# A gap behind each chunk of w_up, held loads, unused products and split last sums in a ternary feed-forward kernel

## The chip, the cores and the metric

The kernel runs on the 8 cores of one Trainium2 chip. Each core takes 1024 of the 8192 rows of the input and has its own copy of all weights; the cores do not talk to each other. The metric is the device time of the slowest core, in microseconds (us); lower is better.

## What is computed

A state-space layer with a residual and a layernorm, then a feed-forward layer with a residual and a layernorm. The three feed-forward matrices (each 64 MB in float32) are rounded to the three values -s, 0 and s, where s is the mean of the absolute values of the whole matrix. No element of a matrix can be rounded before all of that matrix has been read once.

```python
def ternary_quant(w):
    scale = jnp.mean(jnp.abs(w)) + EPS
    q = jnp.clip(jnp.round(w / scale), -1.0, 1.0) * scale
    return w + jax.lax.stop_gradient(q - w)
...
x = _layernorm(x + _L0_attn_ref(x, ...))
wu, wg, wd = ternary_quant(W_up), ternary_quant(W_gate), ternary_quant(W_down)
up = jnp.einsum('bsd,ed->bse', x, wu)
gate = jnp.einsum('bsd,ed->bse', x, wg)
hidden = jax.nn.silu(up) * gate
x = _layernorm(x + jnp.einsum('bse,de->bsd', hidden, wd))
```

## The kernel before

Each matrix lies in HBM as 64 chunks of 1 MB (128 rows of 8 KB, one row per partition), back to back. The program has three stages that matter here.

**First pass over w_up.** SyncE (SP) issues loads of chunks into eight buffers, `slot[0]` to `slot[7]`, in the order of `sum_chunk`, and the eight 1 MB tiles of u in between; a load waits until the sum of the chunk that was in its buffer eight loads earlier is done. VectorE (DVE) and ScalarE (ACT) sum the absolute values of the chunks into columns of `acc_u`, each taking about half of them (`vec` and `sca`, `w_sum`). The last chunk (chunk 7) comes in four quarters of 256 KB on `slot[7]`, each with a semaphore of its own, `d_l[0]` to `d_l[3]` (L227 to L229): packets of 2 KB instead of 8 KB. ACT sums quarters 0 and 2 (L505 to L508), DVE quarters 1 and 3 (L663 to L665). Meanwhile TensorE (PE), GpSimd (POOL), ACT and DVE compute the first layer for the eight tiles of rows, and PE leaves its result, transposed and in bf16, in `s_fm`.

**The total and the first rounding.** PE waits for all sums, `v_st` and `a_wst` (L392, L393), and multiplies `acc_u` (68 columns) with a matrix of ones (L394), DVE adds the 68 columns up (L678), and `threshold` makes the three constants from the sum (L669 to L673). DVE then rounds chunk 0 in four pieces (256, 256, 512 and 1024 columns) with two instructions each (`quant`, L685 and L688), and PE starts on a piece as soon as it is there. Chunks 0 to 7 are still in the buffers `slot`; all later ones are loaded a second time.

**The matmuls.** PE works through 64 chunks of w_up, 64 of w_gate (L418, 32 matmuls of 512 columns for each chunk) and 64 of w_down (L427). ACT applies silu to the products of w_up (L545) and, between those, sums the chunks of w_gate and then of w_down (`chunk_sum`, L519), which it loads for itself (`load_sum`, L511). PSUM has four buffers for products, so PE's chunk n waits for silu n - 4.

**Queues around the change.** SP's queue holds the loads of the first pass, the four quarters, and right behind them the second loads of w_up (L241) into the three buffers `stq`; the first three (chunks 8, 9 and 10) wait only for first-layer work that ended long before. ACT's queue: the last sums, then the loads of w_gate chunks 0 and 1 for its own sums (L511), then a wait until tiles 7 and 6 of the first layer's result are stored (`d_st[7]`, `d_st[6]`), since the loads of w_gate chunks 2 and 3 go into those buffers, then two sums, then silu 0. POOL issues these two stores (L289) once the thresholds are there (`v_h`). DVE's queue: the last sums, the thresholds, the roundings. PE's queue: the total, then the matmuls.

Of the kernel before, what the change touches and what calls it, by code (L numbers as in the profile page):

```python
# [7 lines left out]
F32, BF16 = mybir.dt.float32, mybir.dt.bfloat16  # L8
AF = mybir.ActivationFunctionType
AXX = mybir.AxisListType.X  # L10
# [7 lines left out]
EC = 64  # L18
CH = 2048
# [4 lines left out]
def build_core():  # L24
    nc = bass.Bass("TRN2", target_bir_lowering=False, dynamic_dma_scratch_size=8192)
# [4 lines left out]
    wcb_in = nc.dram_tensor("w_c_rank_b_state", [128, 256], F32, kind="ExternalInput").ap()  # L30
    wcm_in = nc.dram_tensor("w_c_model", [128, D // 2], F32, kind="ExternalInput").ap()
    dvec_in = nc.dram_tensor("d_vec", [1, D], F32, kind="ExternalInput").ap()
    wu_in = nc.dram_tensor("w_up", [EC, 128, CH], F32, kind="ExternalInput").ap()
    wg_in = nc.dram_tensor("w_gate", [EC, 128, CH], F32, kind="ExternalInput").ap()
    wd_in = nc.dram_tensor("w_down", [EC, 128, CH], F32, kind="ExternalInput").ap()
    ident_in = nc.dram_tensor("ident", [128, 128], F32, kind="ExternalInput").ap()
    out = nc.dram_tensor("out", [T, D], F32, kind="ExternalOutput").ap()
# [3 lines left out]
    EN = es.enter_context  # L41
# [9 lines left out]
    d_l = [sem(f"d_l{q}") for q in range(4)]  # L51
# [8 lines left out]
    v_st, v_red, v_h = sem("v_st"), sem("v_red"), sem("v_h")  # L60
# [3 lines left out]
    t_h, t_mm, t_bt, t_dv = sem("t_h"), sem("t_mm"), sem("t_bt"), sem("t_dv")  # L64

    a_ut, a_sq, a_sT, a_wst = sem("a_ut"), sem("a_sq"), sem("a_sT"), sem("a_wst")
# [6 lines left out]
    identb = EN(nc.sbuf_tensor("identb", [128, 128], BF16))  # L73
    ones = EN(nc.sbuf_tensor("ones", [128, 128], F32))
    hc = EN(nc.sbuf_tensor("hc", [128, 12], F32))
    acc_u = EN(nc.sbuf_tensor("acc_u", [128, 68], F32))
    acc_s = EN(nc.sbuf_tensor("acc_s", [128, 2 * EC], F32))
    accr = EN(nc.sbuf_tensor("accr", [128, 4], F32))
    bnst = EN(nc.sbuf_tensor("bnst", [128, TT * 24], F32))
# [8 lines left out]
    with ExitStack() as s:  # L88
        slot = [s.enter_context(nc.sbuf_tensor(f"slot{i}", [128, CH], F32)) for i in range(16)]
# [121 lines left out]
    with nc.Block() as block:  # L211

        @block.sync
        def _(e):
            def load_u(t):
                e.dma_start(out=slot[8 + t][:], in_=u_in[128 * t:128 * (t + 1), :]).then_inc(d_u[t], 16)

            for i in range(EC):
                if i == 1:
                    load_u(0)  # L220
                if i % 6 == 0 and 0 < i < 6 * TT:
                    load_u(i // 6)
                if i >= 8:
                    sum_waits(e, i - 8)
                if i < EC - 1:
                    e.dma_start(out=slot[i % 8][:], in_=wu_in[sum_chunk(i)]).then_inc(d_w[i % 8], 16)
            for q in range(4):  # L227
                e.dma_start(out=slot[7][:, 512 * q:512 * (q + 1)],
                            in_=wu_in[7][:, 512 * q:512 * (q + 1)]).then_inc(d_l[q], 16)  # L229
            def load_z(n):  # L230
                e.dma_start(out=zb[n][:].rearrange("p (t x) -> p t x", x=512),
                            in_=z_scr[:, :, 512 * n:512 * (n + 1)].rearrange("t p x -> p t x")).then_inc(d_z[n], 16)

            for n in stq_chunks:
                if n == RES:
                    e.wait_ge(t_y, 4 * TT)
                    e.wait_ge(t_sT, 2 * TT)
                    e.wait_ge(t_r, TT)
                if n >= RES + 3:
                    e.wait_ge(v_q, v_q_of(stq_chunks[stq_load(n) - 3]))  # L240
                e.dma_start(out=quant_src(n)[:], in_=chunk_src(n)).then_inc(d_q[stq_load(n) % 3], 16)  # L241

                if n == 133:
                    e.wait_ge(*mm_done(127))
                    load_z(0)
                if n == 140:
                    load_z(1)
                if n == 150:
                    e.wait_ge(a_st, 2 * EC)
                    load_z(2)  # L250
                if n == 181:
                    e.wait_ge(*mm_done(177))
                    load_z(3)
            for t in range(TT - 1):
                e.wait_ge(a_o, 3 * (t + 1) if t < TT - 2 else 3 * (TT - 2) + 2)
                e.wait_ge(v_o, t + 1 if t < TT - 2 else TT)
                e.dma_start(out=out[128 * t:128 * (t + 1), :], in_=ost[t][:]).then_inc(d_out, 16)
            for half in range(2):
                if half:
                    e.wait_ge(a_o, 3 * (TT - 2) + 4)  # L260
                else:
                    e.wait_ge(v_o, TT + 2)
                e.dma_start(out=out[128 * (TT - 1):128 * TT, 1024 * half:1024 * (half + 1)],
                            in_=ost[TT - 1][:, 1024 * half:1024 * (half + 1)]).then_inc(d_out, 16)
            e.wait_ge(d_out, 16 * (TT + 1))
# [27 lines left out]
        def _(e):  # L293
# [95 lines left out]
                e.matmul(into[:, 0:1], ones[:], accr[:, m:m + 1], start=True, stop=True).then_inc(t_h, 1)  # L389


            e.wait_ge(v_st, len(vec) + 3)  # L392
            e.wait_ge(a_wst, len(sca) + 3)  # L393
            e.matmul(ps_r[:, 0:68], ones[:], acc_u[:, 0:68], start=True, stop=True).then_inc(t_h, 1)  # L394
            e.wait_ge(a_sT, 2 * TT)

            for n in range(2 * EC):

# [56 lines left out]
        def _(e):  # L455
# [49 lines left out]
            for q in (0, 2):  # L505
                e.wait_ge(d_l[q], 16)
                e.activation(out=junk[:, 1024 + 256 * q:1536 + 256 * q], in_=slot[7][:, 512 * q:512 * (q + 1)],
                             func=AF.Abs, accum_out=acc_u[:, 64 + q:65 + q]).then_inc(a_wst, 1)  # L508

            def load_sum(j):  # L510
                e.dma_start(out=gate_buf[sum_buf(j)][:], in_=sum_src(j)).then_inc(d_s[sum_buf(j)], 16)  # L511
# [61 lines left out]
        def _(e):  # L573
# [82 lines left out]
            for i in range(6 * TT, EC - 2, 2):  # L656
# [2 lines left out]
            e.wait_ge(d_w[6], 16 * 8)  # L659
            e.tensor_reduce(out=acc_u[:, 62:63], in_=slot[6][:, 0:1024], axis=AXX,  # L660
                            op=ALU.add, apply_absolute_value=True).then_inc(v_st, 1)
            for q in (1, 3):
                e.wait_ge(d_l[q], 16)  # L663
                e.tensor_reduce(out=acc_u[:, 64 + q:65 + q], in_=slot[7][:, 512 * q:512 * (q + 1)], axis=AXX,  # L664
                                op=ALU.add, apply_absolute_value=True).then_inc(v_st, 1)  # L665

            def threshold(m, total):

                e.tensor_scalar(out=col(m, 1), in0=total[:, 0:1], scalar1=-2.0 ** -25, scalar2=-5e-9,  # L669
                                op0=ALU.mult, op1=ALU.add).then_inc(v_h, 1)  # L670
                e.tensor_scalar(out=col(m, 0), in0=total[:, 0:1], scalar1=2.0 ** -25, scalar2=5e-9,
                                op0=ALU.mult, op1=ALU.add).then_inc(v_h, 1)
                e.tensor_scalar(out=col(m, 2), in0=total[:, 0:1], scalar1=2.0 ** -24, scalar2=1e-8,  # L673
                                op0=ALU.mult, op1=ALU.add).then_inc(v_h, 1)
                e.wait_ge(v_h, 3 * m + 3)

            e.wait_ge(t_h, 1)
            e.tensor_reduce(out=accr[:, 0:1], in_=ps_r[:, 0:68], axis=AXX, op=ALU.add).then_inc(v_red, 1)  # L678
            e.wait_ge(v_red, 1)
            threshold(0, accr)  # L680

            def quant(n, lo=0, hi=CH):

# [136 lines left out]
```

## Time and profile before

| | |
|---|---|
| time, median of 3 runs | 1580.89 us (1580.01 to 1580.92) |
| the profiled execution's own time | 1586.83 us |
| its span, slowest core (4) | 1585.3 us (cores: 1582.6 to 1585.3) |
| PE busy | 1410.8 us, 89% |
| DVE busy | 947.0 us, 60% |
| ACT busy | 484.3 us, 31% |
| HBM read, written | 410.23 MB, 16.78 MB |
| mean granted TensorE clock | 0.944 |

PE is busy most of the span, but a busy share is an average over stages with different limits. The 40 slices of the page show the first six slices (some 240 us) with a half-busy PE and DMA engines that never rest, and then a PE that is always busy. The chain of waits says which work ended last at each point.

### The profile page before, as it was taken

What the parts mean: (1) busy time and instruction counts of PE and PEld (TensorE: products, weight loads), DVE (VectorE), ACT (ScalarE), POOL (GpSimd) and SP (SyncE); (2) the same over time, 40 slices, a digit from 0 to 9 for tenths busy, and PEclk for the clock granted to TensorE, in tenths of its full rate; (3) what the DMA queues carried; (4) which work ended last, traced back from release to release, by engine and by line L of the source; (5) the groups of instructions that cost most, each with busy time, mean ns of one, the idle gap of its engine ahead of it and who ended that gap; (6) DMA issues with size and microseconds to landing.
All of it is one profiled execution on the core that took longest, in us unless ns stands there. A gap on an engine that the chain in (4) does not pass through costs nothing.

```text
span 1585.3 us, 17181 instructions; the slowest of 8 cores (1582.6 to 1585.3 us)
## 1 busy us (share of the span) xinstructions
PE 1410.8 (89%) x6600; PEld 656.2 (41%) x6600; DVE 947.0 (60%) x725; ACT 484.3 (31%) x527; POOL 48.9 (3%) x47
## 2 busy tenths in 40 slices
PE   7333208999999999999999999999999999999997
PEld 3222103444444444444444444444444444444443
DVE  3755536555555455556776677667655755756675
ACT  2655433644444434423333333331011010000104
POOL 1222100000000000000000000000000000000000
PEclk9666558999999999999999999999999999999998
DMA  9999999999999999669999999995556644444645
GB/s 293 337 336 334 333 331 301 335 324 325 326 320 325 326 329 306 209 193 328 327 327 327 326 327 329 320 315 195 185 183 196 192 173 153 143 155 159 202 143 213
DMA packets 62738, 428.12 MB, mean 270 GB/s; under 512 B 6577, under 2 KB 6833, under 8 KB 11969
## 3 DMA queue, kind: packets, MB, share of 16 engines
q1 hardware_dynamic: 42464, 283.13, 54.1%
q10 hardware_dynamic: 19042, 135.51, 26.1%
q0 software_dynamic: 1152, 8.39, 1.3%
q8 instruction: 53, 0.87, 0.2%
q14 instruction: 27, 0.22, 0.0%
HBM read 410.23 MB, written 16.78 MB: 269 GB/s over the span
## 4 chain that ended last, share of the span: by engine, by line
PE 86%; DMA 10%; DVE 1%; issue 1%; ACT 1%; SPq 0%; ACTq 0%; DVEq 0%
PE ps L418 56%; PE ps L427 28%; DMA slot<-w_up 6%; DMA slot<-u 3%; PE ps_u L358 1%; DMA dv_s<-d_vec 1%; ACT slot L469 1%; PE ps_u L299 0%; PE ps_f L329 0%; PE ps_r L369 0%; DVE bnst L637 0%; DVE acc_u L620 0%; DVE slot L633 0%; PE ps_s L343 0%; PE ps_y L382 0%
## 5 line engine op out<-in xcount | busy, mean ns | idle before, releaser
L418 PE MATMUL ps<-s_fm,tern 128*128 128x512 bf16 x4096 | 886.3, 380 | 1.9 <-DVE tern L688 1.9
L418 PEld LDWEIGHTS ps<-s_fm,tern 128*128 128x128 bf16 x4096 | 401.2, 98 | 486.1 <-issue 4.6
L685 DVE TENSOR_SCALAR tern<-stq,hc 128x2048 bf16<-128x2048 f32 x178 | 229.0, 1286 | 450.5 <-PE ps L418 245.0
L688 DVE SCALAR_TENSOR_TENSOR tern<-stq,hc,tern 128x2048 bf16<-128x2048 f32 x178 | 418.6, 2352 | 18.6
L427 PE MATMUL ps<-tern,hid 128*128 128x512 bf16 x1920 | 414.7, 379 | 0.0
L519 ACT ACTIVATE sts<-sts 128x2048 f32<-128x2048 f32 x96 | 183.4, 1910 | 324.6 <-DMA sts<-w_down 262.7
L427 PEld LDWEIGHTS ps<-tern,hid 128*128 128x128 bf16 x1920 | 187.8, 98 | 226.8 <-issue 0.5
L559 ACT ACTIVATE z<-z,nmr,rstd 128x512 f32<-128x512 f32 x32 | 23.0, 800 | 390.6 <-DMA z<-z_scr 390.6
L545 ACT ACTIVATE hid<-ps,hc 128x1024 bf16<-128x1024 f32 x64 | 71.1, 1114 | 142.1 <-PE ps L418 129.2
L358 PE MATMUL ps_u<-ident_s,slot 128*128 128x128 f32 x128 | 30.6, 420 | 79.8 <-DMA slot<-u 75.0
L469 ACT ACTIVATE slot<-slot 128x2048 f32<-128x2048 f32 x37 | 70.5, 1911 | 56.8 <-DMA slot<-w_up 56.8
L726 DVE SCALAR_TENSOR_TENSOR hid<-ps,hc,hid 128x1024 bf16<-128x1024 f32 x64 | 81.8, 1279 | 0.0
L519 ACT ACTIVATE slot<-slot 128x2048 f32<-128x2048 f32 x30 | 57.2, 1908 | 47.4 <-DMA slot<-w_gate 45.5
L620 DVE TENSOR_REDUCE acc_u<-slot 128x1 f32<-128x2048 f32 x22 | 50.2, 2282 | 28.2 <-DMA slot<-w_up 28.1
L358 PEld LDWEIGHTS ps_u<-ident_s,slot 128*128 128x128 f32 x128 | 24.4, 220 | 87.0 <-issue 86.4
L394 PE MATMUL ps_r<-acc_u,ones 128*128 128x68 f32 x2 | 0.7, 436 | 54.6 <-DVE acc_u L664 54.6
L280 POOL TENSOR_TENSOR slot<-slot,dvb 128x512 f32<-128x512 f32 x32 | 39.6, 1268 | 108.6 <-PE ps_u L358 108.6
L628 DVE CAST rb<-ps_r 64x128 bf16<-64x128 f32 x8 | 2.3, 283 | 52.7 <-PE ps_r L369 52.7
L427 PE MATMUL ps<-ternx,hid 128*128 128x512 bf16 x128 | 27.8, 379 | 0.0
L694 DVE SCALAR_TENSOR_TENSOR z<-ps,hc,z 128x512 f32<-128x512 f32 x32 | 22.1, 745 | 6.9 <-PE ps L427 6.9
L487 ACT CAST ufm<-ps_u 128x512 bf16<-128x512 f32 x32 | 18.6, 585 | 24.2 <-PE ps_u L358 24.1
L633 DVE TENSOR_TENSOR slot<-slot,ps_y 128x512 f32<-128x512 f32 x32 | 20.7, 684 | 8.0 <-PE ps_y L382 6.7
(88 smaller groups left out, 325.1 us busy)
## 6 DMA issues: line engine op xcount, KB each, us to landing
sts<-w_down ACTq DMA_DIRECT2D x64, 1024.0 KB, 10.1
stq<-w_down SPq DMA_DIRECT2D x64, 1024.0 KB, 5.9
slot<-w_up SPq DMA_DIRECT2D x63, 1024.0 KB, 23.7
stq<-w_gate SPq DMA_DIRECT2D x62, 1024.0 KB, 10.2
stq<-w_up SPq DMA_DIRECT2D x56, 1024.0 KB, 15.2
sts<-w_gate ACTq DMA_DIRECT2D x34, 1024.0 KB, 20.1
slot<-w_gate ACTq DMA_DIRECT2D x30, 1024.0 KB, 24.1
slot<-u SPq DMA_DIRECT2D x8, 1024.0 KB, 28.3
```

Of the source, the lines that this page charges most:

```text
L280: e.tensor_tensor(out=slot[8 + t][:, 512 * q:512 * (q + 1)], in0=slot[8 + t][:, 512 * q:512 * (q + 1)], in1=dvb[:, 512 * q:512 * (q + 1)], ...
L358: tp = e.transpose(ps_u[k % 2][:, 128 * j:128 * (j + 1)], slot[8 + t][:, 128 * c:128 * (c + 1)], ident[:])
L418: mm = e.matmul(pp[:, 512 * h:512 * (h + 1)], tern[n % 3][:, 128 * c:128 * (c + 1)], s_fm[:, T * c + 512 * h:T * c + 512 * (h + 1)], start ...
L427: mm = e.matmul(ps[t // 2][:, 512 * (t % 2):512 * (t % 2 + 1)], hid[:, T * (4 * g + k) + 128 * t:T * (4 * g + k) + 128 * (t + 1)], tern_of ...
L469: e.activation(out=(w if i < EC - RES else junk)[:], in_=w[:], func=AF.Abs, accum_out=acc_u[:, i:i + 1]).then_inc(a_wst, 1)
L519: e.activation(out=hid[:, T * (EC - 2):T * EC] if EC - 2 <= j < EC else w[:], in_=w[:], func=AF.Abs, accum_out=acc_s[:, j:j + 1]).then_inc ...
L545: e.activation(out=hid[:, T * n:T * (n + 1)], in_=ps[n % 4][:], func=AF.Silu, scale=col(0, 2)).then_inc(a_silu, 1)
L559: e.activation(out=zb[b][:, 512 * t:512 * (t + 1)], in_=zb[b][:, 512 * t:512 * (t + 1)], func=AF.Identity, scale=rstd1[:, t:t + 1], bias=n ...
L620: e.tensor_reduce(out=acc_u[:, i:i + 1], in_=slot[i % 8][:], axis=AXX, op=ALU.add, apply_absolute_value=True).then_inc(v_st, 1)
L685: e.tensor_scalar(out=dst[:, lo:hi], in0=src[:, lo:hi], scalar1=col(m, 1), scalar2=None, op0=ALU.is_lt).then_inc(v_qa, 1)
L688: e.scalar_tensor_tensor(out=dst[:, lo:hi], in0=src[:, lo:hi], scalar=col(m, 0), in1=dst[:, lo:hi], op0=ALU.is_gt, op1=ALU.subtract).then_ ...
L726: e.scalar_tensor_tensor(out=hid[:, T * i:T * (i + 1)], in0=ps[i % 4][:], scalar=col(1, 2), in1=hid[:, T * i:T * (i + 1)], op0=ALU.mult, o ...
```

## The change

It has five parts.

1. w_up is laid out with 136 rows for each chunk, of which 128 are used: 64 KB of zeros lie behind each 1 MB. The data read, the size of the rows and the number of packets stay.
2. SP waits for all sums of w_up before it issues the second loads of w_up (chunks 8, 9 and 10).
3. The last quarter is shared: DVE sums 256 of its columns, ACT the other 256, into a new column 68 of `acc_u`.
4. The total is put together differently. DVE adds up columns 0 to 63 ahead of time (`accr`), and PE adds six products of one column each (`accr` and columns 64 to 68) in PSUM, each as soon as its sum is there. DVE's addition behind the product is gone; `threshold` reads PSUM.
5. PE computes products that nobody reads: 8 once the first quarter has landed, and 6 behind the total (`keep_awake`).

```diff
-    wu_in = nc.dram_tensor("w_up", [EC, 128, CH], F32, kind="ExternalInput").ap()
+    wu_in = nc.dram_tensor("w_up", [EC, 136, CH], F32, kind="ExternalInput").ap()[:, 0:128, :]
...
-    acc_u = EN(nc.sbuf_tensor("acc_u", [128, 68], F32))
+    acc_u = EN(nc.sbuf_tensor("acc_u", [128, 69], F32))
...
                 if n == RES:
+                    e.wait_ge(v_st, len(vec) + 3)
+                    e.wait_ge(a_wst, len(sca) + 4)
                     e.wait_ge(t_y, 4 * TT)
                     e.wait_ge(t_sT, 2 * TT)
                     e.wait_ge(t_r, TT)
...
-            e.wait_ge(v_st, len(vec) + 3)
-            e.wait_ge(a_wst, len(sca) + 3)
-            e.matmul(ps_r[:, 0:68], ones[:], acc_u[:, 0:68], start=True, stop=True).then_inc(t_h, 1)
             e.wait_ge(a_sT, 2 * TT)
+
+            def keep_awake(k):
+                for i in range(k):
+                    e.matmul(ps[3][:, 0:512], identb[:], s_fm[:, 512 * i:512 * (i + 1)], start=True, stop=True)
+
+            e.wait_ge(d_l[0], 16)
+            keep_awake(8)
+            e.wait_ge(v_red, 1)
+            e.matmul(ps_r[:, 0:1], ones[:], accr[:, 0:1], start=True, stop=False)
+            for q in range(4):
+                if q % 2:
+                    e.wait_ge(v_st, len(vec) + 2 + q // 2)
+                else:
+                    e.wait_ge(a_wst, len(sca) + 2 + q // 2)
+                e.matmul(ps_r[:, 0:1], ones[:], acc_u[:, 64 + q:65 + q], start=False, stop=False)
+            e.wait_ge(a_wst, len(sca) + 4)
+            e.matmul(ps_r[:, 0:1], ones[:], acc_u[:, 68:69], start=False, stop=True).then_inc(t_h, 1)
+            keep_awake(6)
...
+            e.wait_ge(d_l[3], 16)
+            e.wait_ge(a_wst, len(sca) + 1)
+            e.activation(out=junk[:, 0:256], in_=slot[7][:, 1792:2048], func=AF.Abs,
+                         accum_out=acc_u[:, 68:69]).then_inc(a_wst, 1)
...
+            e.wait_ge(v_st, len(vec) + 1)
+            e.wait_ge(a_wst, len(sca) + 1)
+            e.tensor_reduce(out=accr[:, 0:1], in_=acc_u[:, 0:64], axis=AXX, op=ALU.add).then_inc(v_red, 1)
             for q in (1, 3):
                 e.wait_ge(d_l[q], 16)
-                e.tensor_reduce(out=acc_u[:, 64 + q:65 + q], in_=slot[7][:, 512 * q:512 * (q + 1)], axis=AXX,
+                e.tensor_reduce(out=acc_u[:, 64 + q:65 + q],
+                                in_=slot[7][:, 512 * q:1024 if q == 1 else 1792], axis=AXX,
                                 op=ALU.add, apply_absolute_value=True).then_inc(v_st, 1)
...
             e.wait_ge(t_h, 1)
-            e.tensor_reduce(out=accr[:, 0:1], in_=ps_r[:, 0:68], axis=AXX, op=ALU.add).then_inc(v_red, 1)
-            e.wait_ge(v_red, 1)
-            threshold(0, accr)
+            threshold(0, ps_r)
...
-        "w_up": by_hidden(L0_ffn_W_up),
+        "w_up": np.ascontiguousarray(np.pad(by_hidden(L0_ffn_W_up), ((0, 0), (0, 8), (0, 0)))),
```

## Rows read from the trace of the kernel before

**Rows 1.** The page's 40 slices: granted TensorE clock in tenths, and GB/s moved.
```profile
PEclk9666558999999999999999999999999999999998
...
GB/s 293 337 336 334 333 331 301 335 324 325 326 320 325 326 329 306 209 193 328 327 327 327 326 327 329 320 315 195 185 183 196 192 173 153 143 155 159 202 143 213
```

**Rows 2.** Chain of waits, core 4: start us, us, what.
```profile
218.19 23.69 DMA slot<-w_up
...
245.50 437.10 PE ps L418 x2016
```

**Rows 3.** Windows, core 4: start:end, us, granted clock, DMA share, GB/s.
```profile
120.00:215.00 95.00, 0.61 1.00 335
700.00:900.00 200.00, 1.00 1.00 326
```

**Rows 4.** The same view, core 5, one microsecond of the w_down stage.
```profile
1304.00:1305.00 1.00, 1.00 1.00 418
```

**Rows 5.** DMA packets of core 4 in 225:230, 230:235, 235:240 and 240:245.
```profile
DMA packets 229, 1.58 MB, mean 317 GB/s; under 512 B 23, under 2 KB 23, under 8 KB 40
...
DMA packets 491, 1.35 MB, mean 270 GB/s; under 512 B 56, under 2 KB 56, under 8 KB 416
...
DMA packets 339, 1.69 MB, mean 338 GB/s; under 512 B 38, under 2 KB 38, under 8 KB 164
...
DMA packets 227, 1.61 MB, mean 322 GB/s; under 512 B 24, under 2 KB 24, under 8 KB 33
```

**Rows 6.** DMA queue of SP's loads, core 4, from 0 to 241.93.
```profile
q1 hardware_dynamic: 11093, 77.71, 96.6%
```

**Rows 7.** Timeline of all engines, core 4: start us, us, engine, line, instruction.
```profile
238.35 0.61 ACT L507 ACTIVATE junk<-slot 128x512 bf16<-128x512 f32 x1
...
240.62 0.63 ACT L507 ACTIVATE junk<-slot 128x512 bf16<-128x512 f32 x1 [1.57 <-DMA slot<-w_up]
240.78 1.39 ACTq L511 DMA_DIRECT2D sts<-w_gate  x2
...
241.97 0.69 DVE L664 TENSOR_REDUCE acc_u<-slot 128x1 f32<-128x512 f32 x1 [2.54 <-DMA slot<-w_up]
...
242.91 0.67 PE L394 MATMUL ps_r<-acc_u,ones 128*128 128x68 f32 x2 [54.63 <-DVE acc_u L664]
243.68 0.23 DVE L678 TENSOR_REDUCE accr<-ps_r 128x1 f32<-128x68 f32 x1 [1.03 <-PE ps_r L394]
...
244.15 0.15 DVE L673 TENSOR_SCALAR hc<-accr 128x1 f32<-128x1 f32 x1
```

**Rows 8.** Timeline of PE, core 4: eight float32 passes with their weight loads.
```profile
16.08 1.97 PE L316 MATMUL ps_r<-wcb_s,m_s 128*128 128x64 f32 x8
```

**Rows 9.** Windows of PE, core 4: PE busy (records), granted clock, DMA share, GB/s.
```profile
245.50:249.00 3.50, 3.50 (x9) 0.50 0.99 332
249.00:249.50 0.50, 0.50 (x4) 0.77 0.96 393
```

**Rows 10.** Timeline of DVE, core 4: roundings of chunks 1 and 4.
```profile
250.94 2.35 DVE L688 SCALAR_TENSOR_TENSOR tern<-slot,hc,tern 128x2048 bf16<-128x2048 f32 x1
...
261.41 1.29 DVE L685 TENSOR_SCALAR tern<-slot,hc 128x2048 bf16<-128x2048 f32 x1 [0.81 <-PE ps L418]
```

**Rows 11.** Timeline of ACT, core 4: w_gate loads, first sum, first silu.
```profile
257.60 3.43 ACTq L511 DMA_DIRECT2D slot<-w_gate  x2
261.13 1.91 ACT L519 ACTIVATE sts<-sts 128x2048 f32<-128x2048 f32 x1 [19.79 <-DMA z_scr<-slot]
...
267.50 1.11 ACT L545 ACTIVATE hid<-ps,hc 128x1024 bf16<-128x1024 f32 x1
```

**Rows 12.** DMA queues, core 4, in 245:250 and 250:255: packets, MB, share.
```profile
q10 hardware_dynamic: 195, 1.44, 82.8%
q1 hardware_dynamic: 26, 0.16, 9.1%
q0 software_dynamic: 22, 0.18, 8.5%
...
q0 software_dynamic: 214, 1.59, 77.9%
```

## The prediction, made before the changed kernel was run

> **What bounds the kernel now.** I read the 40 slices first. They show two stages: six slices at some 335 GB/s with the TensorE clock falling to 0.5, then full clock to the end [rows 1]. The chain of waits gives the reason. Up to 241.9 us it is made of loads, the last of them a w_up load that took 23.7 us from its issue; from 245.5 us it is L418 without a gap, 437 us for w_up alone [rows 2]. So whatever moves the start of PE at 245.5 moves the end by as much, as long as PE does not then stall, and every part of the change works on that start. In the windows the load stage runs at 335 GB/s with all DMA engines busy [rows 3]. They are held back by something shared: in the w_down stage, where loads are short, one microsecond ran at 418 GB/s at the same share of 1.00 [rows 4]. That is 26 GB/s for each of 16 engines, against 21 in the load stage.
>
> The sum is made against the profiled span of 1585.3 us (1.5 us less than that execution's 1586.83) and the difference is then taken over to the median of 1580.89.
>
> **Held loads (part 2).** Two rows show what they free. Up to 241.93, when the last quarter landed, SP's queue had moved 77.71 MB [rows 6]. What had to be there is 64 chunks and 8 tiles of u, 72 x 1.0486 = 75.50 MB. The other 2.21 MB are second loads that went ahead on fast engines while slow ones still fetched the last quarters. The packets say which. The quarters are 512 packets of 2 KB; taking the small ones off those under 8 KB, 17 fell in 225:230, 360 in 230:235, 126 in 235:240 and 9 in 240:245 [rows 5]. With 32 for each engine, some 12 engines were through by 235 and about four lagged, the last of them by some 7 us. If the loads are held, those four have the memory to themselves from about 234, and may go at 26 GB/s instead of 21: the last 7.9 us shrink by a fifth, -1.6 us for quarter 3; quarter 0, which lands by 238.2 (ACT starts on it at 238.35 without a wait [rows 7]), has 4.2 us of that stretch, -0.85 us. The bounds: 0, if the slow engines are slow by themselves, and 2.21 MB / 328 GB/s = -6.7 us, if all engines ended together. I take -0.85 for quarter 0 and -1.6 for quarter 3, since only the engines that lag can gain.
>
> **The total (parts 3, 4 and the first 8 products).** Before, the clock ran so: quarter 3 landed at 241.93, DVE's sum ended 242.67, PE's product 243.58, DVE's addition 243.91, the thresholds 244.30 [rows 7]. Afterwards PE is a queue in order: from quarter 0 on, 8 products of 512 columns. In the cold stretch 9 records fill 3.5 us [rows 9], and 512 columns at 1.2 GHz are 0.427 us: 3.4 us. Then six float32 products of one column. Each has two passes, and the eight passes with their weight loads took 1.97 us [rows 8]: some 0.24 us a pass, 0.475 a product. Five of them are 2.4 us, and the last ends another 0.5 + 0.2 later. From quarter 0 that is 0.1 + 3.4 + 2.4 + 0.7 = 6.6 us, and the thresholds end 0.35 us later (the addition and its wait, 0.3 us, are gone): quarter 0 + 6.95. Before, it was 244.30 - 238.2 = 6.1. So this is +0.85, and the faster sums of quarter 3 (some 0.3 us less on DVE, with the other half beside it on ACT) buy nothing, since PE is not free when they end. The bounds are 0, if the clock rises during the 8 products, and +1.5, if each small product costs 0.6. Together with -0.85 for quarter 0 the thresholds come when they came: 0. DVE's early addition of 64 columns (0.23 us, as L678) lies in a wait of 2.5 us for a quarter [rows 7] and costs nothing; if the quarters came within a microsecond of each other it would cost that much.
>
> **Clock (the unused products).** Before, chunk 0 began at 245.5 with the clock at 0.50, which rose between 249.0 and 249.5 [rows 9]. At 1.2 GHz a matmul takes 0.427 us, at 2.4 GHz 437.10 / 2016 = 0.217 [rows 2], so these 3.6 us cost half of themselves, 1.8. But DVE has the next say: chunk 1 is rounded at 250.94 + 2.35 = 253.29 [rows 10]. Chunk 1 began at 254.25 (DVE's rounding of chunk 4 at 261.41 waited for the end of chunk 1, and a chunk takes 6.94). So -1.0 us, the price down to DVE's limit. The 6 products behind the total take 1.3 us at 2.4 GHz and 2.6 cold; DVE needs some 1.3 us from the total to the first rounded piece, so when warm they are hidden, and when cold they delay chunk 0 by 1 us that DVE's limit mostly absorbs. Bounds 0 and -1.0.
>
> **Where the held loads go.** They are now issued when the last sum ends, about 2.5 us ahead of the thresholds. Behind that wait on SP stand only loads for chunks that are rounded from 289 us on; no one needs them. But they meet others. ACT's two w_gate loads, issued at 240.78 before [rows 7], now come behind ACT's last sum, some 1.5 us later, and POOL's two stores follow the thresholds. Before, SP's queue was nearly through by then: 9% in 245:250, while the w_gate loads had 83%, and the stores ran at 250 to 255 [rows 12]. ACT needs both stores: its first sum started 261.13, after a wait of 19.79 us for the second, and silu 0 ended 268.61 [rows 11]. PE's chunk 4 needs silu 0, and began at 254.25 + 3 x 6.94 = 275.1. So 6.5 us were spare, and 5.5 once PE is 1.0 us earlier. Afterwards 3.1 MB more stand beside the stores, less what moves before the thresholds, some 0.3 MB: 2.8 MB at 335 to 420 GB/s is 6.7 to 8.4 us of delay if all go ahead of the stores, some 3 if the queues share unevenly in favour of the stores. I take 7.1, the short end of the first pair, because the three queues should share, and the second loads and the stores then end together: a stall of 7.1 - 5.5 = +1.6 us at chunk 4. The bounds are 0 and, if the w_gate loads too are 1.5 us later ahead of the stores, 8.4 + 1.5 - 5.5 = +4.4. Behind it ACT takes 6.1 us for a silu and two sums, less than PE's 6.94, so it happens once.
>
> **The gap (part 1).** No row shows its cost. Packets and bytes stay. The nearest rows are the load stage, one tensor at a time, 335 GB/s, and the stage where two tensors are read at once, 326 GB/s [rows 3]: another mixture of addresses moves the rate by 2.8%. Over the 235 us of the stage that is 6.5 us either way. I take 0, because every engine still reads whole rows of 8 KB in runs of 64 KB, so that the addresses read at one time are spread as before. The Trainium skill has a rule here (DMA: Bandwidth & Descriptors, section Latency and other measured facts): copies whose partitions lie 2 MiB or more apart lose up to half of the rate, at 512 KiB they lose nothing, and a few KiB of padding cure it. By that rule the gap is worth nothing, as the partitions here lie 8 KB apart; no trace of this case varies the pitch.
>
> **Sum:** 0 (held loads and total) - 1.0 (clock) + 1.6 (stores) + 0 (gap) = +0.6 us: span 1585.9, time 1581.5. What a measurement of this kernel can tell from no change is about 0.2%, 3.2 us, and the sum is well below that.
>
> **The rivals.** *B, the gap raises the load rate.* Before, an engine reads the same 64 KB of every 1 MB; after, its share wanders by one place a chunk. If the laggards are slow because of where their share lies, they vanish: quarter 0 comes with the mean engine, at about 234, the thresholds 3.3 us earlier, and a better rate of up to 2.8% adds 6.5. With +0.6 that is -2.7 to -9.2; I take -6, 1575. For it: the laggards, and the 26 GB/s that engines can do. Against: the lag is just as well a matter of the engines' own places. The Trainium skill (HBM Reference, section Specifications (TRN2)) puts a core's share of the memory at about 358 GB/s when both cores of a pair stream, above the 335 of the trace; by that figure an estimate of the gain would be up to 15 us. *C, the gap lowers it.* Chunks of w_up no longer begin on multiples of 1 MB, and the rate falls to the 326 of the mixed stage: +6.5 + 0.6 = +7.1, 1588. It decides from 331 GB/s downwards, where 1.3% of 235 us reach 3.2. For it: rows 3 show such a drop; against: that stage also has two queues. *D, the stores come last.* The held loads and the w_gate loads all go ahead of the stores, the stall at chunk 4 is 4.4 us instead of 1.6, and the sum +3.4; with the small products at 0.6 it is +4.0. I take +3.8, 1584.7. It is slower from the point where silu 0 ends 9.7 us later against the thresholds than now. For it: the held loads are issued 3 us ahead of the stores. Against: the stores got most of the engines as soon as they were there [rows 12]. *E, the hold does nothing:* the laggards gain nothing alone; then +0.85 remains and the sum is +1.4, inside the forecast's own range, 1579 to 1584.
>
> **Chances.** Forecast (with E) 0.45, of it 0.39 within 0.2%, 0.02 faster and 0.04 slower. B 0.30: 0.27 faster, 0.03 same. C 0.12, slower. D 0.13: 0.07 slower, 0.06 same. Faster 0.29, same 0.48, slower 0.23. The range leaves out the far ends of B and C: 1574 to 1586.5.
>
> **What would show it.** Held loads: SP's queue has moved 75.5 MB when the last quarter lands, and that is 240.3 instead of 241.9. Total: the thresholds end 6.95 us behind quarter 0, with PE unbroken in between. Clock: 1.00 when L418 starts, and chunk 1 starting as DVE ends its rounding. Stores: the first w_gate sum starts about 24 us behind the thresholds instead of 16.8, and PE waits for ACT once, at chunk 4. Gap: the rate in 120:215 is 335; a rate of 345 or 326 there makes this prediction wrong on B's or C's side, as would a last quarter before 236.

## The result, and the profile after

The changed kernel takes 1587.9 us in the median (1586.4 to 1590.2), against 1580.9 before: 7.0 us more. The ratio is 1.0047, 95% interval 1.0031 to 1.0063, or 7.4 us. The forecast was 1581.5 and the range ended at 1586.5. In some executions the cores of a die show a lower clock and take longer; they are left out of all medians and ratios here.

| | trace before | before, profiled again | after |
|---|---|---|---|
| the profiled execution's own time | 1586.83 | 1581.49 | 1587.6 |
| span of the slowest core (4 in all three) | 1585.3 | 1579.9 | 1586.0 |
| GB/s in 120 to 215 us | 335 | 340 | 339 |
| thresholds done | 244.3 | 238.1 | 237.2 |
| PE starts on chunk 0 | 245.5 | 239.7 | 239.2 |
| PE ends w_up's chunk 62 | 682.6 | 677.2 | 684.5 |
| PE, from its start, for these 63 chunks | 437.1 | 437.5 | 445.3 |

The trace that the prediction rested on had a slower load stage than the kernel usually has: every other execution profiled for this case read at 338 to 343 GB/s there, on every core. So the second column is the one to compare with. Beside the first, the change seems to cost 0.8 us; beside the second, 6.1. The spans give the first sign. Kernel before, profiled again:

```profile
span 1579.9 us, 17058 instructions; the slowest of 8 cores (1576.9 to 1579.9 us)
```

Changed kernel:

```profile
span 1586.0 us, 17241 instructions; the slowest of 8 cores (1578.0 to 1586.0 us)
```

The cores, which lay within 3 us, now lie 8 us apart: something holds PE up, on some cores more than on others. The chain of waits of the changed kernel, core 4 (start us, us, what), says where:

```profile
238.57 20.49 DMA z_scr<-slot
...
295.65 23.35 DMA slot<-w_gate
...
321.60 1.12 ACT hid L566
...
322.97 361.49 PE ps L435 x1664
```

Before [rows 2] PE's matmuls were one stretch from 245.5 on. Now a store, a w_gate load and a silu stand in front of 323. The timeline of PE, core 4, shows the hole (11 chunks are 352 matmuls):

```profile
239.19 77.87 PE L435 MATMUL ps<-s_fm,tern 128*128 128x512 bf16 x352
322.97 361.49 PE L435 MATMUL ps<-s_fm,tern 128*128 128x512 bf16 x1664 [5.91 <-ACT hid L566]
```

Chunk 11 waits 5.9 us for silu 7. The other cores have the same hole at the same place, 4.1 to 5.7 us on five of them and 2.1 to 2.5 us on two.

The wait costs more than itself, for the clock falls while PE stands still. The windows of PE, core 4 (start:end, us, PE busy and its matmul records, granted clock, DMA share, GB/s), changed kernel:

```profile
321.00:323.00 2.00, 0.03 (x1) 0.50 1.04 340
323.00:327.00 4.00, 4.00 (x10) 0.50 1.01 317
```

Kernel before, profiled again:

```profile
323.00:327.00 4.00, 4.00 (x21) 1.00 0.97 305
```

The granted clock is back at 1.00 from 328 us on. At 1.00, 2016 matmuls of w_gate take 435.1 us, so the 1664 behind the hole should take 359.2; they took 361.5, 2.3 us more. The clock fell to 0.50 on the five cores that waited 4.1 to 5.7 us too; on the two that waited 2.1 and 2.5 us it stayed at 1.00. So core 4's 7.8 us more for these 63 chunks are 5.9 of waiting and 2.3 of slow clock, less 0.5 since its first 11 chunks went faster (77.9 us against some 78.3).

What made silu 7 late begins 90 us earlier, in the windows of core 4 (start:end, us, granted clock, DMA share, GB/s). Changed kernel:

```profile
120.00:215.00 95.00, 0.59 1.00 339
...
230.00:235.00 5.00, 0.50 0.45 131
235.00:240.00 5.00, 0.50 0.99 282
240.00:250.00 10.00, 0.90 1.01 332
250.00:260.00 10.00, 1.00 1.00 309
260.00:290.00 30.00, 1.00 1.00 323
```

Kernel before, profiled again:

```profile
120.00:215.00 95.00, 0.59 1.00 340
...
230.00:235.00 5.00, 0.50 1.06 388
235.00:240.00 5.00, 0.50 0.98 313
240.00:250.00 10.00, 0.77 0.98 382
250.00:260.00 10.00, 1.00 0.88 267
260.00:290.00 30.00, 1.00 0.99 319
```

While the last quarters come in, the DMA engines are now 45% busy and move 131 GB/s instead of 388. Times the widths, 230 to 290 us moves 18.17 MB after and 19.57 MB before: 1.40 MB fewer, 4.2 us at 335 GB/s. SP's queue had moved the following when the last quarter landed (packets, MB, share): 75.50 MB, exactly what had to be there, in the changed kernel,

```profile
q1 hardware_dynamic: 10800, 75.50, 95.9%
```

and in the kernel before, profiled again, 1.6 MB beyond it:

```profile
q1 hardware_dynamic: 11012, 77.11, 96.4%
```

Then everything comes at once. In 245 to 250 us, when the two stores are under way in both, the changed kernel gives the held loads (q1) 59% of the engines, the stores (q0) 43% and the w_gate loads (q10) 2%:

```profile
q1 hardware_dynamic: 117, 0.83, 58.8%
...
q0 software_dynamic: 119, 0.88, 43.1%
...
q10 hardware_dynamic: 16, 0.02, 2.0%
```

In the kernel before, profiled again, they have 5%, 63% and 29%:

```profile
q0 software_dynamic: 178, 1.29, 62.6%
q10 hardware_dynamic: 91, 0.61, 29.2%
q1 hardware_dynamic: 17, 0.11, 5.4%
```

By 290 us SP's queue has moved 78.65 MB in both, so the held loads have caught up, and the stores 2.10 MB. What is missing is all w_gate. Its queue from 0 to 290 us, changed kernel:

```profile
q10 hardware_dynamic: 2296, 13.66, 15.0%
```

Kernel before, profiled again:

```profile
q10 hardware_dynamic: 2493, 15.03, 16.2%
```

How 4 us become 11 is seen in ACT's timeline, core 4. Changed kernel: its first w_gate sum, the last two sums ahead of silu 6 and silu 7, and silus 5 to 7:

```profile
259.56 1.91 ACT L540 ACTIVATE sts<-sts 128x2048 f32<-128x2048 f32 x1 [26.17 <-DMA z_scr<-slot]
...
296.09 1.11 ACT L566 ACTIVATE hid<-ps,hc 128x1024 bf16<-128x1024 f32 x1 [0.51 <-PE ps L435]
...
306.11 1.91 ACT L540 ACTIVATE sts<-sts 128x2048 f32<-128x2048 f32 x1 [4.97 <-DMA sts<-w_gate]
...
308.63 1.11 ACT L566 ACTIVATE hid<-ps,hc 128x1024 bf16<-128x1024 f32 x1 [0.51 <-ACT sts L540]
...
319.08 1.91 ACT L540 ACTIVATE slot<-slot 128x2048 f32<-128x2048 f32 x1 [5.83 <-DMA slot<-w_gate]
...
321.60 1.11 ACT L566 ACTIVATE hid<-ps,hc 128x1024 bf16<-128x1024 f32 x1 [0.51 <-ACT slot L540]
```

Kernel before, profiled again:

```profile
255.26 1.91 ACT L519 ACTIVATE sts<-sts 128x2048 f32<-128x2048 f32 x1 [19.42 <-DMA z_scr<-slot]
...
292.07 1.11 ACT L545 ACTIVATE hid<-ps,hc 128x1024 bf16<-128x1024 f32 x1 [0.51 <-ACT slot L519]
...
300.10 1.11 ACT L545 ACTIVATE hid<-ps,hc 128x1024 bf16<-128x1024 f32 x1 [0.51 <-ACT sts L519]
...
308.14 1.91 ACT L519 ACTIVATE slot<-slot 128x2048 f32<-128x2048 f32 x1 [3.96 <-DMA slot<-w_gate]
310.66 1.11 ACT L545 ACTIVATE hid<-ps,hc 128x1024 bf16<-128x1024 f32 x1 [0.51 <-ACT slot L519]
```

ACT is 4.3 us late at its first sum and 4.0 late at silu 5; up to there it works without a wait, a silu and two sums in 6.0 us. Silu 6 is 8.5 us late and silu 7 10.9. From some 290 us on, SP's loads of w_up come round again and take 42% of the engines in 290 to 322 us in both kernels, and each sum waits for its w_gate load, up to 5.8 us. A silu with its two sums then takes 12.5 and 13.0 us after, 8.0 and 10.6 before. The missing w_gate bytes are fetched at the shared rate: in 290 to 322 us the w_gate queue moved 5.40 MB, 169 GB/s, at which 1.37 MB are 8.1 us (an estimate) and not 4.2. Had ACT kept its times, silu 7 would have ended at 311.8, 5.3 us ahead of the 317.06 at which PE gets to chunk 11. It is 10.9 us later: 10.9 - 5.3 = 5.6, and PE waited 5.9.

### The profile page after: what moved, and what is told of

Read it like the earlier page. It is cut to its first block, busy times and chain, and to the rows that moved or that the text cites. A ratio compares the mean times of both kernels' runs of the same rounds, so it can differ in the third digit from the quotient of the medians.

```text
span 1586.0 us, 17241 instructions; the slowest of 8 cores (1578.0 to 1586.0 us)
## 1 busy us (share of the span) xinstructions
PE 1421.0 (90%) x6624; PEld 661.0 (42%) x6624; DVE 946.1 (60%) x725; ACT 483.3 (30%) x529; POOL 48.6 (3%) x47
## 4 chain that ended last, share of the span: by engine, by line
PE 80%; DMA 14%; ACT 2%; DVE 2%; issue 1%; ACTq 0%; SPq 0%; POOL 0%; DVEq 0%; POOLq 0%
PE ps L435 51%; PE ps L444 28%; DMA slot<-w_up 6%; DMA slot<-u 5%; DMA slot<-w_gate 1%; DMA z_scr<-slot 1%; ACT slot L540 1%; ACT sts L540 1%; PE ps_u L360 1%; DVE acc_u L641 0%; DVE bnst L658 0%; ACT slot L486 0%; PE ps_r L371 0%; ACTq L532 0%; SPq L226 0%
## 5 line engine op out<-in xcount | busy, mean ns | idle before, releaser
L398 PE MATMUL ps<-s_fm,identb 128*128 128x512 bf16 x14 | 6.3, 626 | 46.9 <-DMA slot<-w_up 46.9
## 6 DMA issues: line engine op xcount, KB each, us to landing
sts<-w_gate ACTq DMA_DIRECT2D x34, 1024.0 KB, 13.8
```

## The experiments

Each row gives the ratio to the kernel before with its 95% interval, and the medians of the run and of the kernel before beside it.

| run | kernel | ratio | us |
|---|---|---|---|
| a1_gap | before + gap | 0.9981 (0.9955 to 1.0006) | 1580.6 / 1581.3 |
| a2_hold | before + hold | 1.0029 (1.0005 to 1.0054) | 1587.9 / 1581.3 |
| a3_total | before + parts 3 to 5 | 0.9989 (0.9960 to 1.0017) | 1581.7 / 1581.3 |
| a4_no_hold | after, no hold | 0.9984 (0.9961 to 1.0008) | 1580.7 / 1581.3 |
| b0_before | before, again | 1.0001 (0.9990 to 1.0011) | 1581.5 / 1581.4 |
| b1_spread | after, one sum a silu | 0.9988 (0.9978 to 0.9997) | 1580.1 / 1581.4 |
| b2_early_gate | after, early w_gate loads | 1.0020 (1.0009 to 1.0030) | 1584.3 / 1581.4 |
| b3_hold_one | after, one load held | 0.9992 (0.9982 to 1.0002) | 1580.4 / 1581.4 |
| c1_no_gap | after, no gap | 1.0042 (1.0027 to 1.0057) | 1587.7 / 1581.4 |
| c2_best | after, no hold, one sum a silu | 0.9994 (0.9985 to 1.0003) | 1580.4 / 1581.4 |
| c3_no_products | c2_best without products | 0.9985 (0.9976 to 0.9994) | 1578.9 / 1581.4 |
| c4_before_spread | before, one sum a silu | 1.0001 (0.9991 to 1.0011) | 1581.3 / 1581.4 |

**Which part costs the time?** The first four runs take the parts singly, or one away.

*a1_gap*: the lines of `wu_in` and `"w_up"` from the change's diff, alone.

> The kernel before with the gap behind each chunk of w_up alone. Theory 1 (the gap evens the DMA engines): the last quarter of w_up lands near 233 to 236 us instead of 241.9, SP's queue has moved close to 75.5 MB by then instead of 77.7, and PE starts about 6 us earlier; PE then stalls 3 to 6 us near chunks 10 to 14 behind w_gate sums on ACT, so the time is 1577 to 1581. Theory 2 (the hold evens them, the gap does nothing): the last quarter lands at 241 to 242 and the time is 1580 to 1582.

No difference can be told: the interval reaches 0.06% to the slow side, far from the 0.47% of the whole. *a2_hold*: the two waits alone.

```diff
                 if n == RES:
+                    e.wait_ge(v_st, len(vec) + 3)
+                    e.wait_ge(a_wst, len(sca) + 3)
                     e.wait_ge(t_y, 4 * TT)
```

> The kernel before with only the second loads of w_up held until the last sums. Theory 1 (the gap evens the engines, the hold only frees the memory for the last laggards): the last quarter lands 1 to 2 us earlier, about 240, the DMA engines stand partly idle for some 5 us around the thresholds, and about 1.3 MB of traffic is lost, which comes back as a PE stall of some 4 us by chunk 14: time 1583 to 1586. Theory 2 (the hold evens the engines): the last quarter lands near 233, PE starts 7 us earlier and stalls 6 us or more: time 1581 to 1588.

The hold alone brings the loss: 6.7 us between the medians, 4.6 us by the ratio, whose interval (0.8 to 8.5 us) is wide. On core 4 its engines are as empty in 230 to 235 us, at 37% and 141 GB/s, and its PE has the same wait (engine, line, what for: us in total, times, longest):

```profile
PE ps L420 <- ACT hid L547: 7.9, 3, 5.6
```

*a3_total*: the split sums, the six products and the unused ones, without gap and hold.

> The kernel before with the split last sums, the total in six products and the unused products; no gap, no hold. Both theories: quarters land as before; from quarter 0 to the end of the thresholds about 6.3 us instead of 6.1, since PE is a queue of 8 products and six small ones, so thresholds within 0.5 us of before; clock at 1.00 within 3 us of PE's start on chunk 0; chunk 1 starts up to 1 us earlier. Time 1580 to 1581.5, no difference that can be told.

*a4_no_hold*: the changed kernel without the two waits in `if n == RES`.

> The changed kernel without the hold of the second loads. If the hold is what costs time (DMA engines idle between 230 and 240 us, 1.3 MB not moved, 4 us at 335 GB/s), this is 3 to 6 us faster than the changed kernel: 1582 to 1585, with the PE stall at chunk 11 down from 6 us to about 2 and w_up's 63 chunks ending near 680 us. If instead the early start alone brings the stall (w_gate sums ahead of silus on ACT, starved of DMA), it stays at 5 us or more and the time at 1587 to 1589.

Both are level with before, and in a4_no_hold the 63 chunks take 435.5 to 436.8 us on every core, without a stall. With the hold put on, the loss comes; with it taken off, it goes. One core of eight in the trace of a3_total, core 3, still waits 4.2 us at the same place with no hold at all.

The bytes of w_gate tell more than the hold does. Over the 64 cores of the traces of b0_before, a1_gap to a4_no_hold, c1_no_gap, b3_hold_one (below) and the changed kernel:

| w_gate moved by 290 us | cores | us for the 63 chunks |
|---|---|---|
| 13.4 to 13.8 MB | 18, all with the full hold | 441.2 to 447.5 |
| 14.0 to 14.6 MB | 8, five of them with it | 438.6 to 443.3 |
| 14.8 to 15.8 MB | 38, one of them with it | 435.5 to 438.1 |

Core 3 of a3_total is in the middle row with 14.5 MB; why it was short stays open. *c1_no_gap*, the changed kernel with w_up laid out as before:

> The changed kernel with w_up back to back as before; hold, total and products stay. If the gap does nothing under the hold either: 341 GB/s in 120:215, a PE stall of 4 to 8 us around chunks 7 to 12 on most cores, time 1587 to 1589 like the changed kernel. If the gap takes part in the loss, this is faster, 1581 to 1585.

It is as slow as with the gap, and its load stage ran at 341 GB/s. No run shows an effect of the gap either way.

*b0_before* is the kernel before, unchanged: the trace called "profiled again" above.

> The kernel before, once more, for its trace. The runs with one part alone (hold, total) read w_up at 341 GB/s and had all quarters by 233 to 236 us, though they leave the layout as it was; the trace that the prediction rests on read at 335 and ended 6 us above the median. If that trace was merely a slow load stage, this one shows 340 to 341 GB/s in 120:215, PE's first chunk at 237 to 239 us and spans of 1576 to 1580. If every execution of the kernel before has the slow load stage, it shows 335 GB/s, PE's first chunk at 243 to 245 and spans of 1583 to 1585.

**Is it ACT's queue that turns the missing bytes into time on PE?** *b1_spread* keeps the hold and moves the second sums away from the first seven silus:

```diff
-                for _ in range(2 if n < 7 else 0 if n in (16, 24, 32, 40, 48) else 1):
+                for _ in range(2 if n in (24, 32, 40, 48) else 1):
```

> The changed kernel, hold included, with ACT's second w_gate sum beside each of the first seven silus moved to later silus (24, 32, 40 and 48) and the five left-out ones put back. Theory queue (the traffic that the hold loses costs time only because silus stand behind w_gate sums in ACT's queue): no PE stall at chunks 10 to 14, PE's chunk 63 starts near 675 us, time 1579.5 to 1581.5, 6 to 8 us faster than the changed kernel. Rival (the second loads of w_up themselves or the stores are late): stall and time as in the changed kernel, 1587 to 1589.

The loss is gone. The first silu ran at 265.88, as late as in the changed kernel (265.93), but silu 7 at 295.13 instead of 321.60: PE waits 1.1 us in all, at chunk 4:

```profile
PE ps L435 <- ACT hid L566: 1.1, 1, 1.1
```

*c4_before_spread*, the same line in the kernel before, asks if this gain is one of its own.

> The kernel before with the early second w_gate sums moved to silus 24, 32, 40 and 48, nothing else. On most cores of the kernel before PE does not stall between 240 and 680 us, so at most the 1 to 2.5 us that one core in eight loses: 1580 to 1581.5, a ratio of 0.999 to 1.000. If it is 5 us or more faster, the queue order cost the kernel before as well.

It is not: without the hold there is hardly a stall to remove (2.5 us on one core of eight in b0_before). The edit of b1_spread both takes the silus out from behind the sums and lets the sums, and so the w_gate loads, come later; the run does not part these two.

**Is it the emptiness, and can it be filled?** *b2_early_gate* lets ACT issue its first two w_gate loads ahead of its last sums of w_up:

```diff
+            e.wait_ge(p_z, 4 * TT)
+            e.wait_ge(t_r, TT)
+            load_sum(0)
+            load_sum(1)
             e.wait_ge(d_w[6], 16 * 8)
             e.wait_ge(a_wst, len(sca))
...
-            e.wait_ge(p_z, 4 * TT)
-            e.wait_ge(t_r, TT)
-            load_sum(0)
-            load_sum(1)
```

> The changed kernel, hold included, with ACT's loads of the first two w_gate chunks issued ahead of its last sums, so that something stands behind the last quarters. Theory idle (the cost is the DMA time left empty around the total): 230:235 moves 1.5 MB or more instead of 0.5 to 0.7, the stall at chunk 11 falls from 6 to 0 to 3 us, time 1581 to 1584. Rival (the cost is the pile of second loads beside the two stores, whatever moved before): first w_gate sum still at 258 to 260 us, time 1586 to 1588.

The engines were full in 230 to 235 us, but the hole only moved to 235 to 240, and 2.9 us of the loss stay, since now the quarters are late: the thresholds come at 239.5 us in the mean of the cores, against 237.2 in b0_before. The windows of core 4, then DVE's sum of quarter 3:

```profile
230.00:235.00 5.00, 0.50 1.03 369
235.00:240.00 5.00, 0.84 0.43 156
```

```profile
238.34 0.42 DVE L688 TENSOR_REDUCE acc_u<-slot 128x1 f32<-128x256 f32 x1 [5.12 <-DMA slot<-w_up]
```

That sum began at 232.84 in the changed kernel. No stall came at chunk 11, yet this does not show that the emptiness was filled: w_gate had 13.9 MB by 290 us, hardly more than the 13.7 of the changed kernel, silu 7 ran 5.5 us earlier and PE began 2.7 us later. In these 5 us the w_gate queue had 75% of the engines, SP's 28%. The Trainium skill (DMA: Bandwidth & Descriptors, section Queues, rings and completion order) says that each DMA engine goes round between the queues that have work for it, a packet at a time. This run agrees: loads on another queue took turns with the quarters, whereas second loads on SP's own queue stand behind the quarters on each engine. Those made quarter 3 1.3 us later, these w_gate loads 5.5 us.

*b3_hold_one* holds only chunk 10; chunks 8 and 9 go out behind the quarters as before.

```diff
-                if n == RES:
+                if n == RES + 2:
                     e.wait_ge(v_st, len(vec) + 3)
                     e.wait_ge(a_wst, len(sca) + 4)
```

> The changed kernel with only the third of the second loads (chunk 10) held, chunks 8 and 9 issued at once. Theory idle: 2 MB stand behind the quarters, enough to keep the engines busy until the w_gate loads come, so the stall is 0 to 2 us and the time 1580.5 to 1582.5. Theory that each held load costs its share: a third of the hold's 6.7 us, 1583.

No stall, the engines stay full, and w_gate has 15.0 to 15.5 MB by 290 us on all cores:

```profile
230.00:235.00 5.00, 0.50 1.03 380
```

So it is not the wait as such but the bytes: with 2 MB queued, the engines that are through have work.

**What are the products worth, and is there a version that beats both?** *c2_best* is the changed kernel without the hold and with the line of b1_spread; *c3_no_products* is c2_best without `keep_awake(8)`, its wait, and `keep_awake(6)`.

> The changed kernel without the hold, and with ACT's early second w_gate sums moved to silus 24, 32, 40 and 48: the version that should beat both. No stall on any core, PE's chunk 63 starting within 1 us of 437 us (cold) or 436 us (warm) behind chunk 0: 1579 to 1580, 1 to 2 us faster than before and 7 to 9 faster than the changed kernel.

> The same without the unused products. If they are worth the clock (chunk 1 up to 1 us earlier where the clock is up), this is 0.5 to 1.5 us slower than with them. If what they delay (the six small products stand behind 3.4 us of them) eats the clock's gain, it is the same within 0.5 us or faster: from quarter 0 to the thresholds then 1 us less.

c3_no_products is the fastest of all, 2.4 us below before (0.9985, 0.9976 to 0.9994), and 1.45 us below c2_best. Its total on core 4: DVE's sum of quarter 3, PE's last small product, the first of the thresholds.

```profile
233.46 0.42 DVE L683 TENSOR_REDUCE acc_u<-slot 128x1 f32<-128x256 f32 x1 [0.63 <-DMA slot<-w_up]
...
234.51 0.57 PE L407 MATMUL ps_r<-acc_u,ones 128*128 128x1 f32 x2
...
235.19 0.16 DVE L689 TENSOR_SCALAR hc<-ps_r 128x1 f32<-128x1 f32 x1 [1.31 <-PE ps_r L407]
```

The changed kernel, core 4, the same with its products in front:

```profile
230.89 3.57 PE L398 MATMUL ps<-s_fm,identb 128*128 128x512 bf16 x8 [46.91 <-DMA slot<-w_up]
...
232.84 0.42 DVE L688 TENSOR_REDUCE acc_u<-slot 128x1 f32<-128x256 f32 x1 [0.47 <-DMA slot<-w_up]
...
234.54 1.85 PE L409 MATMUL ps_r<-acc_u,ones 128*128 128x1 f32 x8
...
236.25 0.56 PE L411 MATMUL ps_r<-acc_u,ones 128*128 128x1 f32 x2
...
236.92 0.16 DVE L694 TENSOR_SCALAR hc<-ps_r 128x1 f32<-128x1 f32 x1 [3.67 <-PE ps_r L411]
```

From the start of quarter 3's sum to the first threshold is 1.7 us without products and 4.1 with them: the sums are there, but PE is not free. c2_best and c3_no_products differ by the products alone, and the means of their cores give the account: with products PE starts on chunk 0 at 239.8 instead of 237.1, 2.7 us later (0.3 of it since quarter 3's sum began later in that trace), and needs 1.3 us less for the 63 chunks. That leaves 1.4 us of loss.

## Why the prediction was wrong

**Held loads:** right in kind, size and bytes. 75.50 MB is what SP's queue had moved. Against b0_before, a2_hold starts DVE's sum of quarter 3 at 233.62 in the mean of the cores instead of 234.87, -1.25 us (predicted: -1.6), and that of quarter 1 0.75 us earlier. Of the traces with 338 to 343 GB/s, the seven without any hold lie at 233.8 to 235.1 and the four with the full hold at 232.9 to 233.6, and their means are 1.3 us apart.

**The total:** the distance from quarter 0 to the thresholds was 6.3 us on core 4 and 4.9 on core 1, not 6.95, since some cores had a granted clock of 1.00 by then. At 0.50 the term was close: eight passes took 1.85 us (row L409 above), 0.46 a product against the 0.475 used; at 1.00 they took 1.03 us, 0.26 a product. That agreement was luck: the row it was taken from [rows 8] is of passes with 64 columns, and the granted clock in 16.08 to 18.05 us was 1.00, not 0.50. But held against the old scheme on the same loads, products included, it is a loss: 2.3 us from quarter 3's sum to the thresholds in b0_before, 2.9 to 4.4 in the changed kernel, about 2.0 without the products.

**Clock:** -1.0 predicted; the 63 chunks took 435.5 to 436.9 us in c2_best, 436.7 to 438.1 in c3_no_products, -1.3 in the mean. Yet this gain is less than the 2.7 us by which PE started later. The medians price the whole at +1.45 us; the forecast had booked +0.85 for it in the total and cancelled that against the hold.

**The gap:** 0 predicted, and none could be told alone (a1_gap) or within the change (c1_no_gap). Rival B falls by rate and time. Rival C forecast 1588, which is what was measured, but by accident: the rate was 339 GB/s and not 326, and c1_no_gap is as slow without the gap. The Trainium skill (DMA: Bandwidth & Descriptors, section Latency and other measured facts) says that copies lose rate when their partitions lie 2 MiB or more apart, and none at 512 KiB; by that rule a gap between partitions 8 KB apart is worth nothing. a1_gap agrees, with a ratio of 0.9981 (0.9955 to 1.0006), though no run here varies the pitch between partitions.

**Where the held loads go: the step that failed.** The prediction found the right place of harm, the stores behind the held loads: the first w_gate sum came 22.4 us behind the thresholds (predicted: 24), 17.2 in b0_before. What it then said was wrong: "Behind it ACT takes 6.1 us for a silu and two sums, less than PE's 6.94, so it happens once", a stall of 1.6 us at chunk 4. That 6.1 us is ACT's work alone. It held to 296 us; beyond it each sum waited for its load, since two queues shared the engines, and a silu with two sums took 12.5 to 13.0 us. Chunk 4 waited not at all on core 4 and 0.8 to 1.7 us on three others; chunk 11 waited 5.9. The clock's -1.0 and this +1.6 both lie in the 63 chunks and make +0.6; measured was +7.8 on core 4 (445.3 - 437.5). The stores' term alone is then 5.9 of waiting plus 2.3 of the clock that fell meanwhile, +8.2; that a stall also costs the clock stood in no term. The bound of +4.4 also was one of chunk 4. D, the rival nearest in mechanism, had the sign and the hold as cause, but the same wrong place and 3.2 us too little.

**The base.** The sum was made against a trace with 335 GB/s in the load stage and taken over to the median. The differences hardly suffer from this. The room in front of chunk 11 could be read from either trace: silu 7 ended at 317.7 us on core 4, and PE came to chunk 11 at some 323.4 (682.6 less 52 chunks of 6.91), so 5.7 us were spare, much as in b0_before. The prediction never asked for it.

The account against b0_before on core 4: PE starts 0.5 us earlier and needs 7.8 us more, +7.3 at 684.5 us; the span ends +6.1, so about 1 us comes back later, in work that was not looked at. The medians of the runs stand at +7.0.

## What to carry to other kernels

A prefetch behind the last load of a phase, on the same queue, cost that load only 1.3 us here; it fills the engines that are through. Before holding it, count the bytes that then do not move, and follow them to the first stretch in which the same engines are short: there the debt is paid back at the rate of one queue's share (169 of 339 GB/s here). And an engine's own time for a step (6.0 us) is its pace only while its loads are ahead; read the waits of the following 80 us too, and the spare in front of each consumer, before writing that a delay happens once.

## What the runs showed of the hardware

- One and the same kernel read at 335 GB/s in one execution and at 340 in another, over 235 us some 6 us of its start. One trace is not the base for a sum of 1 us.
- Busy PE does not at once mean a fast clock. In the changed kernel PE worked on core 4 from 230.89 on without a pause, 14 products of 512 columns among it, and the granted clock stayed at 0.50 until 242.0. On four of the eight cores it had risen by 236.

```profile
240.00:242.00 2.00, 2.00 (x6) 0.50 1.01 287
242.00:242.50 0.50, 0.50 (x3) 0.91 1.18 295
```

- PE's wait at chunk 11 of the changed kernel lasted 4.1 to 5.9 us on six cores, and there the granted clock fell from 1.00 to 0.50 while PE stood still. On the other two it lasted 2.1 and 2.5 us and the clock stayed at 1.00. On core 4 the fall cost 2.3 us on top of the 5.9.
- Holding one load of three cost nothing and holding three cost 6.7 us. The price did not grow in proportion to the bytes held: with one held, the two others kept the engines at work and no w_gate bytes were missing later.
- The gap did not bring the engines' last quarters together. DVE's sums of quarter 3 started within 0.4 us of each other on the eight cores of a1_gap, but within 2.2 us in a4_no_hold, which has the gap too, and within 2.7 us in b0_before, which has none.
